# A mixture-of-experts tail: results stored by slot and gathered per token, with a shorter routing chain

## What was changed

Results are now stored by slot, unweighted, by plain transfers on SyncE's queue (column n to rows n*128 onwards of `yrows`). At the end GpSimd gathers, for each batch and choice, the 128 rows of its tokens: 32 indirect DMAs of 256 KB. A pair over its expert's capacity reads a row of zeros, which is the only one that is filled at the start. The weights stay with the tokens and enter in the last two sums. The one-hot product now carries the token alone (24 columns in place of 96). The choice of experts for the first 13 batches moves ahead of the barrier, into VectorE's list of the attention, and its table `iota` is loaded there.

```diff
+        def choose(v, link, first, last):
+            n, part = last - first, slice(first, last)
+            for c in range(TOPK):
+                src = logits if c == 0 else lg2
+                link(v.tensor_reduce(tops[c][:, part], src[:, part], AX, ALU.max))
+                link(v.tensor_tensor(eq[:, part], src[:, part], over_e(tops[c][:, part], n), ALU.is_equal))
+                link(v.scalar_tensor_tensor(cand[:, part], eq[:, part], -100.0, ...))
+                link(v.tensor_reduce(tops[2][:, part], cand[:, part], AX, ALU.min))
+                link(v.tensor_tensor(oh[:, c, part], cand[:, part], over_e(tops[2][:, part], n), ALU.is_equal))
+                if c == 0:
+                    link(v.scalar_tensor_tensor(lg2[:, part], oh[:, 0, part], -3e38, logits[:, part], ALU.mult, ALU.add))
...
-                            for n in range(TOPK * B):
-                                sp.dma_start(yrows[n * P:(n + 1) * P, :], oad...)
+                            sp.dma_start(iota[:], rope_in[:, 4 * HD:4 * HD + E]).then_inc(iota_loaded, 16)
+                            sp.dma_start(yrows[SLOTS:SLOTS + P, :], oad...)
...
                 rows_x(bK)
+                dve.wait_ge(iota_loaded, 16)
+                dve.wait_ge(lg_out, SOON)
+                choose(nc.vector, Link(dve, pick_link), 0, SOON)       # SOON = B - 3
                 residual(bL, g0)
...
             def _(sp):
-                for b in range(B):
-                    sp.dma_start(yg[b % NY], yrows[0:TOPK * B * P, :]...[b]).then_inc(y_back[b % NY], 16)
+                for u in range(UNITS):
+                    for q in range(2):
+                        sp.wait_ge((y_act, y_dve)[q], u + 1)
+                        n = column(u, q)
+                        sp.dma_start(yrows[n * P:(n + 1) * P, :], ys[u % 4][q][:]).then_inc(landed[u % 4][q], 16)
...
             def _(pool):
-                for u in range(AHEAD):
+                for u in range(UNITS):
                     for q in range(2):
                         gather(u, q)
-                for u in range(UNITS):
-                    for q in range(2):
-                        pool.wait_ge((y_act, y_dve)[q], u + 1)
-                        add_rows(u, q)
-                    if u + AHEAD < UNITS:
-                        for q in range(2):
-                            gather(u + AHEAD, q)
+                for i in range(4):
+                    for q in range(2):
+                        pool.wait_ge(landed[i][q], 16 * (UNITS // 4))
+                for b in range(B):
+                    if b >= NY:
+                        pool.wait_ge(y_summed, b - NY + 1)
+                    for c in range(TOPK):
+                        n = c * B + b
+                        g.indirect_dma_start(out=yg[b % NY][:, c, :], out_offset=None, in_=yrows[:, :],
+                                             in_offset=bass.IndirectOffsetOnAxis(ap=slot_row[:, n:n + 1], axis=0))\
+                            .then_inc(y_back[b % NY], 16)
...
             def _(dve):
-                largest(0); lg2; largest(1)                            # all 16 batches, 11 operations
+                choose(v, rlink, SOON, B)
...
-                rlink(v.tensor_scalar(wk[:, 0:B], m[3][:], 1024.0, None, ALU.mult))
-                rlink(v.tensor_copy(wh[:], wk[:]))
-                rlink(v.tensor_tensor(wl[:], wk[:], wh[:], ALU.subtract))
-                for n, t in enumerate((token1, wh, wl)):
-                    v.tensor_tensor(parts4[:, :, n, :], flat_hot, bc(t...), ALU.mult).then_inc(hot_made, 1)
-                for i in range(4):
-                    v.tensor_tensor(spot_hot[:, s, :], bc(slots...), bc(spot[:, s]...), ALU.is_equal)   # 8 columns each
+                v.tensor_tensor(parts1[:], flat_hot, bc(token1...), ALU.mult).then_inc(hot_made, 1)
+                for s in range(SB):                                     # SB = 32
+                    ins = v.tensor_scalar(spot_hot[:, s, :], slots[:], spot[:, s:s + 1], None, ALU.is_equal)
...
+                # after the gathers are released: slot_row, then the weights wk
...
                 for b in range(B):
-                    v.tensor_tensor(x[:, b, :], x[:, b, :], yg[b % NY][:, 0, :], ALU.add).then_inc(y_first, 1)
+                    v.scalar_tensor_tensor(x[:, b, :], yg[b % NY][:, 0, :], wk[:, b:b + 1], x[:, b, :], ALU.mult, ALU.add)
...
-                    ins = nc.tensor.matmul(bank[BF][:, 0:8 * E], spot_hot[:, s, :], parts4[:, s]...)
+                    ins = nc.tensor.matmul(bank[BF][:, 0:2 * E], spot_hot[:, s, :], parts1[:, s, :], ...)
```

More of the change, by code:

```diff
@@ L879, in build, with over_e @@
         logits = sb("logits", [P, B, E])
-        yrows = nc.dram_tensor("yrows", (TOPK * B * P + 2 * E * P, D), F32, kind="Internal").ap()
+        eq, lg2 = sb("eq", [P, B, E]), sb("lg2", [P, B, E])
+        iota = sb("iota", [P, E])
+        oh = sb("oh", [P, TOPK, B, E])
+        cand = sb("cand", [P, B, E])
+        tops = [sb(f"tops{i}", [P, B]) for i in range(3)]
+        SOON = B - 3
+        def over_e(t, n):
+            return bc(t.rearrange("p (b a) -> p b a", a=1), [P, n, E])
+        def choose(v, link, first, last):
[4 more added lines that the diff above has]
+                link(v.tensor_tensor(eq[:, part], src[:, part], over_e(tops[c][:, part], n), ALU.is_equal))
+                link(v.scalar_tensor_tensor(cand[:, part], eq[:, part], -100.0,
+                                            bc(iota[:].rearrange("p (a e) -> p a e", a=1), [P, n, E]), ALU.mult, ALU.add))
+                link(v.tensor_reduce(tops[2][:, part], cand[:, part], AX, ALU.min))
+                link(v.tensor_tensor(oh[:, c, part], cand[:, part], over_e(tops[2][:, part], n), ALU.is_equal))
+                if c == 0:
+                    link(v.scalar_tensor_tensor(lg2[:, part], oh[:, 0, part], -3e38, logits[:, part], ALU.mult, ALU.add))
+        SLOTS = 2 * E * P
+        yrows = nc.dram_tensor("yrows", (SLOTS + P, D), F32, kind="Internal").ap()
         with ExitStack() as part:
@@ L928, in build @@
             row_stored = [sem(f"row_stored{i}") for i in range(2)]
+            iota_loaded, pick_link = sem("iota_loaded"), sem("pick_link")
             gw_loaded, gw_high, gw_split, w_loaded, w_hi, w_lo, w_stored = (
@@ L968, in step @@
                             sp.wait_ge(cleared, 1)
-                            for n in range(TOPK * B):
-                                sp.dma_start(yrows[n * P:(n + 1) * P, :], oad[:].rearrange("p h d -> p (h d)"))\
-                                    .then_inc(rows_zero, 16)
+                            sp.dma_start(iota[:], rope_in[:, 4 * HD:4 * HD + E]).then_inc(iota_loaded, 16)
+                            sp.dma_start(yrows[SLOTS:SLOTS + P, :], oad[:].rearrange("p h d -> p (h d)"))\
+                                .then_inc(rows_zero, 16)
                     if b := at(5):
@@ L1357, in norm @@
                         if b.i is None and b.off == 0:
-                            dve.wait_ge(rows_zero, 16 * TOPK * B)
+                            dve.wait_ge(rows_zero, 16)
                         wait(dve, gated, b.at(4, 2 * c - 6))
@@ L1831, in build @@
             w_all = sb("w_all", [P, 2, 3 * KT * EH], F16, part)
[L1833 to L1837, removed]
             ohb = sb("ohb", [P, TOPK, B, E], BF16, part)
@@ L1843, in build @@
             tot, cum = (scratch[:, n * COUNTS:(n + 1) * COUNTS].rearrange("p (e s) -> p e s", e=E) for n in (1, 2))
-            cand = scratch[:, 3 * COUNTS:3 * COUNTS + B * E].rearrange("p (b e) -> p b e", e=E)
             psel = scratch[:, 4 * COUNTS:5 * COUNTS].rearrange("p (s e) -> p s e", e=E)
-            m = [sb(f"m{i}", [P, B], F32, part) for i in range(4)]
             rw = [sb(f"rw{i}", [P, B], F32, part) for i in range(3)]
             ps, far, over, spot = (sb(n, [P, SB], F32, part) for n in ("ps", "far", "over", "spot"))
-            wk, wh, wl = (sb("wk", [P, SB], F32, part), sb("wh", [P, SB], F16, part), sb("wl", [P, SB], F16, part))
+            wk = sb("wk", [P, SB], F32, part)
             tri = sb("tri", [P, P], BF16, part)
@@ L1855, in build @@
             token1 = sb("token1", [P, SB], F16, part)
-            spare = sb("spare", [P, E, 2], F32, part)
+            first_row = sb("first_row", [P, E], F32, part)
+            slot_row = sb("slot_row", [P, SB], mybir.dt.int32, part)
             half_hot = sb("half_hot", [P, SB, E, 2], F16, part)
[L1858 to L1861, removed]
+            parts1 = sb("parts1", [P, SB, E * 2], F16, part)
+            found = sb("found", [P, E * 2], F32, part)
             src_row = sb("src_row", [P, E * 2], mybir.dt.int32, part)
-            dst_row = sb("dst_row", [P, E * 2], mybir.dt.int32, part)
             NX, AHEAD = 16, 8
@@ L1875, in build @@
             w_back, out_set = sem("w_back"), sem("out_set")
-            iota_loaded, tri_zero, tri_ready, segs_zero, segs_ready, rt_link, rt_diff, rt_exp, rt_oh, rt_tot = (
```

(101 more changed lines are left out.)

## The computation

```python
def _L1_ffn_ref(hidden_states, gate_w, w1, w2, w3):   # 12 experts, top 2, T = 2048 tokens
    cap = math.ceil(T / E * 1.25)                      # 214 slots per expert
    logits = x @ gate_w.T
    probs = softmax(logits); rw, sel = top_k(probs, 2); rw = rw / rw.sum(-1)
    def per_expert(e, we1, we2, we3):
        fm = (sel.T == e).ravel(); pos = cumsum(fm) - 1
        # the first cap (token, choice) pairs of the expert, in order, are its rows
        xs = x[tok]
        h = silu(xs @ we1.T * (xs @ we3.T)) @ we2.T
        return tok, h * rw[tok, slot]                  # 0 where the slot is empty
    out = zeros((T, H)).at[toks].add(contribs)
x = x + _L1_ffn_ref(_layernorm(x), gate_w, w1, w2, w3)
```

## Where the time went without the edit

| stretch, us | what runs | PE busy, us | DVE busy, us | PE clock | DMA share | GB/s |
|---|---|---|---|---|---|---|
| 330 to 340 | start of the attention, fill of `yrows` | 6.17 | 1.84 | 1.00 | 1.04 | 390 |
| 950 to 960 | routing | 0.03 | 9.27 | 0.50 | 0.90 | 293 |
| 970 to 980 | gathers of rows, first unit | 7.51 | 1.67 | 0.50 | 0.72 | 210 |
| 990 to 1000 | units | 10.00 | 5.99 | 1.00 | 0.62 | 210 |
| 1020 to 1030 | last scatters | 0.00 | 0.26 | 0.56 | 0.47 | 191 |
| 1040 to 1050 | read back, sums, stores | 0.00 | 7.10 | 0.50 | 1.04 | 414 |

### Profiler output for the unedited kernel

How to read it: one execution, slowest core, us unless ns; L and a number is a source line. 1 busy time by engine, 2 the same in 40 slices (tenths; PEclk the granted TensorE clock), 3 DMA queues, 4 the chain that set the end, 5 groups by cost and what they waited for, 6 DMA issues and landing times. The chain is left out here.

```text
span 1063.8 us, 25081 instructions
## 1 busy us (share of the span) xinstructions
PE 882.1 (83%) x8708; PEld 525.5 (49%) x8732; DVE 762.4 (72%) x1499; ACT 675.5 (63%) x1174; POOL 543.5 (51%) x616
## 2 busy tenths in 40 slices
PE   4666888999985799999999999999999998825920
PEld 3443334444442356655665665566656665514710
DVE  5899788888861476777777778777777778554536
ACT  5786956767652377767776776777777767502610
POOL 2453472000026466567666756675677565414750
PEclk9878899999998899999999999999999999955965
DMA  9973020000008211001101100111011000054669
GB/s 312 377 241 109 1 79 1 0 0 0 0 1 294 94 37 37 22 27 47 33 17 44 45 25 20 44 35 35 20 45 35 30 17 14 22 186 131 209 238 384
DMA packets 56496, 87.97 MB, mean 83 GB/s; under 512 B 7152, under 2 KB 29680, under 8 KB 55408
## 3 DMA queue, kind: packets, MB, share of 16 engines
q1 hardware_dynamic: 50288, 70.35, 19.5%
q0 software_dynamic: 3840, 12.59, 3.5%
q10 hardware_dynamic: 2304, 4.20, 1.0%
HBM read 59.06 MB, written 27.79 MB: 82 GB/s over the span
## 5 line engine op out<-in xcount | busy, mean ns | idle before, releaser
L1052 POOL TENSOR_TENSOR sm<-sm,mx 128x512 f32<-128x512 f32 x128 | 130.4, 1040 | 125.5 <-DVE mx L1326 125.5
L1143 ACT ACTIVATE pT<-bank 128x512 f32<-128x512 f32 x256 | 139.3, 601 | 28.2 <-PE bank L1527 23.0
L1321 DVE TENSOR_TENSOR sm<-bank,amask 128x512 f32<-128x512 f32 x128 | 82.3, 685 | 55.2 <-PE bank L1513 54.5
L1331 DVE TENSOR_REDUCE mxa<-bank 128x4 f32<-128x512 f32 x128 | 82.1, 683 | 16.4 <-PE bank L1513 16.0
L649 POOL TENSOR_TENSOR rr<-sc,root 128x1 f32<-128x1 f32 x16 | 8.8, 551 | 162.0 <-DVE sc L751 162.0
L262 PE MATMUL bank<-attn_w,xTp 128*128 128x512 f16 x192 | 75.7, 394 | 9.7 <-ACT qkf L1154 7.1
L1555 PE MATMUL bank<-pT,vaug 128*32 128x128 f32 x2048 | 82.5, 279 | 0.4 <-ACT pT L1143 0.4
L1136 ACT ACTIVATE sm<-sm 128x512 f32<-128x512 f32 x128 | 77.2, 636 | 7.6 <-POOL sm L1052 7.3
L1326 DVE TENSOR_REDUCE mx<-sm 128x4 f32<-128x512 f32 x128 | 81.2, 676 | 0.0
L263 PE MATMUL bank<-attn_w,xTp 128*128 128x512 f16 x192 | 75.3, 392 | 0.0
L264 PE MATMUL bank<-attn_w,xTp 128*128 128x512 f16 x192 | 74.9, 390 | 0.0
(11 more groups left out here) (298 smaller groups left out, 2389.3 us busy)
## 6 DMA issues: line engine op xcount, KB each, us to landing
yrows<-oad SPq DMA_DIRECT2D x32, 256.0 KB, 3.0
attn_w<-yrows SPq DMA_DIRECT2D x16, 512.0 KB, 9.0
w_raw<-experts_dram SPq DMA_DIRECT2D x16, 288.0 KB, 2.9
wsplit<-w_two SPq DMA_DIRECT2D x16, 288.0 KB, 2.1
w_all<-wsplit SPq DMA_DIRECT2D x2, 2304.0 KB, 12.7
x<-x_dram SPq DMA_DIRECT2D x16, 256.0 KB, 8.1
ctxT<-ctxT_dram SPq DMA_DIRECT2D x16, 256.0 KB, 5.4
raw<-ffn_gate_dram SPq DMA_DIRECT2D x4, 1024.0 KB, 9.1
```

The source lines that it names most:

```text
L1052: nc.gpsimd.tensor_tensor(sm4[n % 4][:], sm4[n % 4][:], bc(mx4[n % 4][:].rearrange("p (h a) -> p h a", a=1), [P, 4, P]), ALU.subtract).the ...
L1143: nc.scalar.activation(pT[at % 4][:].rearrange("p h q -> p (h q)"), bank[BP[n % 2]][:], ACT.Copy if n < 8 else ACT.Exp).then_inc(t_out, 1)
L1321: nc.vector.tensor_tensor(sm4[n % 4][:], bank[BS[n % 2]][:].rearrange("p (h k) -> p h k", h=4), bc(amask[b.p][:].rearrange("p (a k) -> p a ...
L1331: nc.vector.tensor_reduce(mxa[:, e, 4 * u:4 * u + 4], bank[BS[e]][:].rearrange("p (h k) -> p h k", h=4), AX, ALU.max)\
```

## On the chip

Change in run time: +0.29%.

The changed kernel takes 1068.74 us (median of 20 runs, 1066.49 to 1072.8) against 1065.46 us for the kernel before (20 runs, 1063.23 to 1068.52): a ratio of 1.0029 with a 95% interval of 1.0018 to 1.0039, so about 3.3 us slower. The profiled execution of the changed kernel is the slowest of its 20, 1072.8 us with a span of 1071.1; in it the attention starts at 321.74 us instead of 317.81, in code that the change does not touch. Times across the two profiles are therefore compared from the start of the attention, that is with 3.93 us taken off the later one.

The account below looks back on a forecast made before the run. After the barrier VectorE's routing, TensorE's units, GpSimd's indirect transfers from about 1005 us and last the DMA engines set the end. Results stored near 1017 us plus a 47 us tail gave 1064; predicted 1065 us, range 1058 to 1073.

Parts of the forecast that it names:

- the sign: Whole kernel, direction of the change in time: faster 0.37, same 0.32, slower 0.31.
- a gain of 12 to 13 us: Last unit evicted and stored near 1017 us, where the last scatter landed at 1029.6 us before.
- 6 of them in the routing: Routing after the barrier: shorter chain, less the barrier's delay, starts the first unit about 6 us earlier, net.
- a tail of 47 us: End of kernel: 32 gathers 40.7 us, landing 2.7, two sums 1.4, store 2.5; 47 us against 34 before.
- the units would run through: TensorE's units, held by GpSimd at 1004.51 us before, now run through, the last ending near 1013 us.
- nine microseconds: TensorE, from the transposes at 1004.51 us, taken as the tenth unit's, to the last unit's end: about nine microseconds.
- the forecast's 2 us: VectorE before the barrier: early choice for 13 batches, some 4 us in a 1.88 us hole, delays it about 2 us.
- the 32 single comparisons: VectorE's routing chain: 32 small comparisons at an estimated 0.1 to 0.13 us save about 0.8 of 4.55 us.
- leaving out the 32 fills: Before the attention: without the fills its start may gain about one microsecond.
- The landing in that sum: End of kernel: after the 32 gathers' 40.7 us, 2.7 us for the last rows to land.
- The rival named ahead: Tail: gathers and stores saturate the DMA engines, last rows land 6 us late, about 1071 us; slower 0.31.

## Looking back

### Why the prediction was wrong about the sign, and what of its mechanism held

The main cause of the measured 3.3 us is the new end of the kernel. The gather of the results is paced by GpSimd, which issues 32 indirect transfers of 256 KB one after another, 1.38 us from start to start. The tail, from the first of them to the end, takes 51.7 us, 17.6 us more than with the plain reading before (34.1 us), while all that the change does ahead of it gains only 14.3 us. It was shown by putting 16 plain reads of the same bytes in the gathers' place with the rest of the change left as it is: that kernel took 1051.96 us, its tail 33.5 us.

- The forecast was 1065 us, no change in time, as a gain of 12 to 13 us by the time the last result is stored, 6 of them in the routing, against a tail of 47 us in place of 34 that gives it all back. The measured time, 1068.74 us, is slower, by a ratio of 1.0029.
- That the units would run through once GpSimd had no scatters between them held: after TensorE's last product the results landed in 3.3 us, where the scatters before had trailed it by 10.9. Counted from the start of the attention in the two profiles, the last result is in memory 15.0 us earlier and the first read of the results is issued 14.3 us earlier.
- That the forecast's 12 to 13 us for this come as near as they do is luck. It put the end of the last unit at 1013 us, which is 1004.51 us, where TensorE was held up before, plus nine; the 6 us that the routing was to save are not in it. With them the same sum gives about 1007 us, and a total near 1059. Against that, nine microseconds were too few. The transposes at 1004.51 us are those of the eleventh of twelve units, not of the tenth, and in the changed kernel it is 12.2 us from the same transposes to the end of the last product (1003.11 to 1015.26). They begin 5.3 us earlier than before, counted from the start of the attention. The two errors cancel in part.
- That the routing would save 6 us net was too much: the first gather of token rows is issued 4.4 us earlier, and TensorE's first transposes of them begin 4.6 us earlier (970.56 us before; the 974.56 us given there for the first unit belongs to the second). The choice of experts behind the barrier saved 1.73 us, the weights 1.43, the products 1.97, and the steps from the last comparison to the first gather 0.51. The table's wait of 1.74 us is gone, but the early choice of experts, moved ahead of the barrier, is 4.4 us of operations in front of an addition that had only 1.88 us to spare, and so it delays the barrier by 2.3 us, which the forecast's 2 us had about right. The miss is the 32 single comparisons: they were estimated to save 0.8 us at 0.1 to 0.13 us each; they take 0.163 us each (5.21 us) and cost 0.66 us.
- That leaving out the 32 fills might gain about a microsecond did not show: from the start of the attention to VectorE's addition for its last batch but one (bK) it is 609.88 us before and 609.77 us after, in one profile each. The fills filled the DMA engines, but nothing that sets the time waited for them.
- The step that failed is the size of the tail, put at 47 us: 32 gathers at 1.27 us, 2.7 us to land, two sums and a store. It took 51.7. The term that is missing is that VectorE's sums stretch GpSimd's issues, from 0.95 us to as much as 1.46. The 31 steps between the first issue and the last take 42.7 us; at 1.25 us a step they would take 38.9. That is 3.8 us, more than the 3.3 us by which the kernel became slower. With the final sums cut to 8 of 512 columns every issue took 0.95 us, the issues started 1.25 us apart, the tail was 46.5 us and the time 1065.22 us, not clear of the 1066.46 us of the kernel before beside it: the forecast's 47 us are what the gathers cost beside an almost idle VectorE.
- The landing in that sum was also too short, because 2.7 us is the landing of a scatter; in the kernel before, the gathers of token rows had a median of 3.7 us from issue to landing. The last gather lands 5.0 us after its issue starts. But the sum counted the whole last issue beside the landing, and of the two errors 1.0 us remains.
- The rival named ahead, DMA engines saturated by gathers and stores together, gave a time in the right direction for the wrong reason. With half of every row gathered the kernel took 1068.23 us: the DMA share in the tail fell to 0.58 at 174 GB/s, and the tail stayed at 51.1 us, the landing of the last rows at 5.04 us.

The Trainium skill, "DMA: Bandwidth & Descriptors", section "SWDGE vs HWDGE vs iDMA", states that the descriptors (the commands to the DMA engines) of a transfer issued from SyncE's or ScalarE's queue come from hardware, and those of a transfer issued from GpSimd, direct or indirect, from software that runs on GpSimd. The traces agree as far as they go: GpSimd is busy for 0.00 us of the tail with plain reads, and it is busy 0.95 us or more for each gather. At 1.25 us from start to start for 256 KB the gathers cannot exceed 210 GB/s (256 KB / 1.25 us), where the plain reads and stores before ran at 414 GB/s together.

### What to carry to other kernels

Replacing scatters that trail the work by gathers that follow it takes the indirect transfers from under the computation and puts them bare at the end: count them there at their start-to-start pace, against the pace of the plain transfers that they replace, and not only what disappears. Price a transfer by rows of its own kind and direction, and look at what VectorE will be doing on tensors in SBUF when each issue starts. Enter a gain of an earlier stage into the sum of the next one. A DMA share of 0.9 in a stretch does not show that the DMA engines limit it; halving the bytes tests it, and here it showed that they don't.

### What the runs showed that was not expected

A gather's issue on GpSimd is stretched by VectorE operations with two tensors in SBUF: from 0.95 us to as much as 1.44 us beside plain additions and 1.46 us beside weighted sums of 128x512 elements, and not at all when the sums are 8 columns wide. A gather of token rows that started at 975.45 us in the changed kernel, beside a VectorE copy out of PSUM, took 0.94 us.

What counts is whether a sum is already running when the issue starts. In the changed kernel 22 of the 32 issues overlap a sum. The 14 that start during one are all longer, by what is left of that sum less about 0.13 us: 1.46 us with 0.63 us left (the issue at 1034.30), 1.15 us with 0.33 us left (1027.33), 1.05 us with 0.23 us left (1039.99). The 8 that start first take 0.95 us, even where a whole sum runs inside the issue:

```profile
1047.86 0.95 POOL L1990 DMA_INDIRECT attn_w<-yrows,slot_row  x1 [0.30 <-issue]
1047.97 0.75 DVE L2116 SCALAR_TENSOR_TENSOR x<-attn_w,wk,x 128x512 f32<-128x512 f32 x1 [1.69 <-DMA attn_w<-yrows,slot_row]
```

What GpSimd waits for at that point no run here shows.

The Trainium skill, "SBUF — State Buffer", section "Who interferes with whom", says that a VectorE instruction with two inputs in SBUF contends with a GpSimd instruction that reads SBUF. This agrees with these runs if a gather counts as a reader by its column of indices, which no run here shows. The Trainium skill says in the same section that a probe saw a `tensor_tensor` not stall a DMA. On that the measurement here differs, for an indirect one: 0.95 against up to 1.44 us.

Halving the bytes shortened the landing of most gathers and not that of the last. The median from issue to landing fell from 4.8 to 3.6 us, but the last took 5.04 us from the start of its issue, against 5.00 us with whole rows; why is open.
